# Loading a quantized bias over 128 partitions instead of 32, in a DMA-fed linear layer

## Chip, cores and metric

The kernel runs on one core of one Trainium2 chip. The metric is the device time of one execution in microseconds (us). A profile is of one execution; its span runs from the first to the last instruction.

## What is computed

A linear layer with a residual, whose weight and bias are the stored ones plus a weighted sum of 32 quantized tables (N = 32, IN = OUT = 1024, 2048 tokens, all float32 or int32):

```python
dW = jnp.einsum('i,ijk->jk', scale * wscale, wq.astype(f32)) + jnp.dot(scale, wzp.astype(f32))
W = weight + dW
db = jnp.einsum('i,ij->j', scale * bscale, bq.astype(f32)) + jnp.dot(scale, bzp.astype(f32))
b = bias + db
return jnp.einsum('bsi,oi->bso', x, W) + b      # and x is added to this
```

The quantized weights `wq` are 32 tables of 1024x1024 int32, 134 MB in all. The quantized bias `bq` is 32 rows of 1024 int32, 128 KB.

## The kernel before

The work is cut into 16 units of 64 output rows. For each unit, 8 ring tiles of 1 MB come in through SP's queue (L168); the ring has 5 slots, and a tile's transfer is issued when DVE has consumed the tile five before it. A tile holds four tables at once, one to every fourth partition, so DVE adds a tile with one operation whose scalar is a column of `coef_f` (L253). A unit starts from `stage`, the 64 rows of the stored weight (L174, for unit 0 L414), into which POOL has added the residual's diagonal.

When a unit is summed, PE folds the four partitions of a group (`add_w`, L301), ACT adds the zero point's term and takes it out of PSUM, PE turns it (`turn_w`, L310), and PE multiplies all tokens with it (L362); the products are turned back and go into `y`. The turned `x` lies in `xT`, made at the start by PE and ACT from `y` as 16 tiles (L279, L423). The last unit works in half banks and its results go out in four stores (L182).

The small inputs come through ACT's queue at the start (L410 to L419). Three rows of 32 numbers make `coef_row`, which PE spreads over all partitions (L273, ahead of the fifth tile of x); DVE makes `coef_f` and `zp_sum` of it. For the bias, three columns of 32 numbers (`b_coef`, `bscale_col`, `zp_col`), the 32 rows of `bq` and the bias row are loaded into 33 partitions. DVE dequantizes them ahead of ring tile 4 (`bias_rows`, L229 to L235), and PE makes the bias as a column for each unit, in both halves of the partitions, with 32 products of 33 rows (L287); ACT takes it out (L426). `bq_rows` and `b_rows` lie in the half of `W` that unit 1 uses, so DVE waits for `b_done` ahead of ring tile 8, the first of unit 1 (L244). PE runs these products between the turns of x and `add_w(0)`.

Of the kernel before, what the change touches and what calls it, by code (L numbers as in the profile page):

```python
# [5 lines left out]
ALU = mybir.AluOpType  # L6
# [3 lines left out]
I32 = mybir.dt.int32  # L10

P = 128
H = P // 2
F = 4
# [6 lines left out]
def cond_linear_residual(nc: bass.Bass, x, scale, wq, wscale, bq, bscale, zp, weight, bias, out):  # L21
# [20 lines left out]
    with ctx:  # L42
# [23 lines left out]
        coef_f = sb("coef_f", [P, NF])  # L66
        zp_terms = sb("zp_terms", [1, N])
        zp_sum = sb("zp_sum", [P, 1])
        bscale_col = sb("bscale_col", [N, 1])
        zp_col = sb("zp_col", [N, 1], I32)  # L70
        zp_colf = sb("zp_colf", [N, 1])
        b_coef = sb("b_coef", [N + 1, 1])
        b_col = sb("b_col", [P, UNITS])

        acc = ctx.enter_context(nc.psum_tensor("acc", [P, Q, BANK], F32))
# [5 lines left out]
        stage_loaded = sem("stage_loaded")  # L81
        coefs_loaded = sem("coefs_loaded")
        bias_loaded = sem("bias_loaded")

        stage_zeroed = sem("stage_zeroed")
        zeroed = sem("zeroed")
# [25 lines left out]
        block = ctx.enter_context(nc.Block())  # L112


        b_rows = W[0:N + 1, 1, 0:OUT]
        bq_rows = W[0:N, 1, OUT:2 * OUT].bitcast(I32)

        coef = acc[:, Q - 1, 0:N + 1]

        def x_turn(t):  # L120
            return turn[:, t % 2 * 2:t % 2 * 2 + 2, :].rearrange("p s f -> p (s f)")
# [85 lines left out]
        @block.vector  # L207
        def _(dve):
            dve.wait_ge(picked, F)
            nc.vector.reduce_sum(fold[:, :], pick[:, :, :].rearrange("p a c -> p c a"), axis=AX.X).then_inc(setup, 1)  # L210
            nc.vector.reduce_sum(group[:, :], pick[:, :, :], axis=AX.X).then_inc(setup, 1)

            dve.wait_ge(coefs_loaded, 3 * 16)
            nc.vector.tensor_tensor(coef_row[:, 0:N], scale_row[:, :], wscale_row[:, :], ALU.mult).then_inc(row_ready, 1)
            nc.vector.tensor_tensor(zp_terms[:, :], scale_row[:, :], zp_row[:, :], ALU.mult).then_inc(setup, 1)
            dve.wait_ge(setup, 3)
            nc.vector.reduce_sum(coef_row[:, N:N + 1], zp_terms[:, :], axis=AX.X).then_inc(row_ready, 1)
            dve.wait_ge(coef_spread, 1)

            nc.vector.tensor_scalar(coef_f[:, :], coef[:, 0:NF], group[:, 0:1], None, ALU.mult).then_inc(coef_ready, 1)  # L220
            nc.vector.tensor_copy(zp_sum[:, :], coef[:, N:N + 1]).then_inc(setup, 1)
            for a in range(1, F):
                dve.wait_ge(coef_ready, a)
                nc.vector.scalar_tensor_tensor(
                    out=coef_f[:, :], in0=coef[:, a * NF:(a + 1) * NF], scalar=group[:, a:a + 1], in1=coef_f[:, :],
                    op0=ALU.mult, op1=ALU.add).then_inc(coef_ready, 1)
            dve.wait_ge(coef_ready, F)

            def bias_rows():  # L229
                dve.wait_ge(bias_loaded, 5 * 16)  # L230
                nc.vector.memset(b_coef[N:N + 1, :], 1.0).then_inc(b_rows_ready, 1)
                nc.vector.tensor_copy(zp_colf[:, :], zp_col[:, :]).then_inc(setup, 1)
                dve.wait_ge(setup, 5)
                nc.vector.tensor_scalar(b_rows[0:N, :], bq_rows[:, :], bscale_col[:, 0:1], zp_colf[:, 0:1],  # L234
                                        ALU.mult, ALU.add).then_inc(b_rows_ready, 1)  # L235

            for t in range(UNITS * NF):
                u, i = t // NF, t % NF
                part = W[:, u % 2, :]
                if i == 0:  # L240
                    dve.wait_ge(resid_added, 2 * (u + 1))
                    if u == 1:

                        dve.wait_ge(b_done, 1)  # L244
                    if u >= 2:

                        dve.wait_ge(w_added, u - 1)
                if t == RING - 1:
                    bias_rows()
                dve.wait_ge(tile_loaded[t % RING], 16 * (t // RING + 1))  # L250
                if i:
                    dve.wait_ge(summed, t)
                nc.vector.scalar_tensor_tensor(  # L253
                    out=part, in0=ring[:, t % RING, :], scalar=coef_f[:, i:i + 1],
                    in1=part if i else stage[:, :], op0=ALU.mult, op1=ALU.add).then_inc(summed, 1)

            dve.wait_ge(w_added, UNITS + 1)
            dve.wait_ge(setup, 5)
            nc.vector.tensor_scalar(last_folded(1), last_added(1), zp_sum[:, 0:1], None, ALU.add).then_inc(half_folded, 1)
            dve.wait_ge(w_turned, UNITS + 1)  # L260
            nc.vector.tensor_copy(last_WT(1), last_w_turned(1)).then_inc(half_ready, 1)

            for q in range(Q):
                dve.wait_ge(y_turned, (UNITS - 1) * PAIRS + q + 1)
                nc.vector.tensor_copy(last_y(q), last_turned(q)).then_inc(banks_free, 1)  # L265

        @block.tensor
        def _(pe):
            pe.wait_ge(ident_ready, 1)
            for t in range(TT):  # L270
                if t == X_TILE:
                    pe.wait_ge(row_ready, 3)
                    nc.tensor.matmul(coef, ones_row[:, :], coef_row[:, :], start=True, stop=True).then_inc(coef_spread, 1)  # L273
                if t % X_TILE == 0:
                    pe.wait_ge(x_loaded[t // X_TILE], 16)
                if t >= 2:
                    pe.wait_ge(xT_ready, t - 1)
                for k in range(KT):
                    mm = nc.tensor.transpose(x_turn(t)[:, k * P:(k + 1) * P],  # L279
                                             y[:, t, k * P:(k + 1) * P], ident[:, :])  # L280
                mm.then_inc(x_turned, 1)

            pe.wait_ge(b_rows_ready, 2)
            for u in range(UNITS):

                for p0 in range(0, P, H):
                    mm = nc.tensor.matmul(acc[p0:p0 + H, 0, u:u + 1], b_rows[:, u * H:(u + 1) * H], b_coef[:, :],  # L287
                                          start=True, stop=True)
            mm.then_inc(b_done, 1)
            pe.wait_ge(xT_ready, TT)  # L290
            pe.wait_ge(setup, 1)
# [111 lines left out]
        def _(act):  # L403
            def row(v):
                return v.rearrange("(a n) -> a n", a=1)

            def column(v):
                return v.rearrange("(n a) -> n a", a=1)

            act.dma_start(scale_row[:, :], row(scale)).then_inc(coefs_loaded, 16)  # L410
            act.dma_start(wscale_row[:, :], row(wscale)).then_inc(coefs_loaded, 16)
            act.dma_start(zp_row[:, :], row(zp)).then_inc(coefs_loaded, 16)
            act.wait_ge(stage_zeroed, 1)
            act.dma_start(stage[0:P:F, :], paired_rows(weight[0:H, :])).then_inc(stage_loaded, 16)  # L414
            act.dma_start(b_coef[0:N, :], column(scale)).then_inc(bias_loaded, 16)
            act.dma_start(bscale_col[:, :], column(bscale)).then_inc(bias_loaded, 16)
            act.dma_start(zp_col[:, :], column(zp)).then_inc(bias_loaded, 16)
            act.dma_start(bq_rows[:, :], bq).then_inc(bias_loaded, 16)
            act.dma_start(b_rows[N:N + 1, :], row(bias)).then_inc(bias_loaded, 16)  # L419

            for t in range(TT):
                act.wait_ge(x_turned, t + 1)
# [79 lines left out]
```

## Time and profile before

| what | us |
|---|---|
| time, median of 3 runs | 381.82 (381.68 to 381.94) |
| the profiled execution: time | 381.75 |
| the profiled execution: span | 379.5 |
| DVE busy | 306.5 (81% of the span) |
| PE busy | 300.1 (79%) |
| ACT busy, POOL busy | 74.6, 32.6 |
| moved by DMA | 155.58 MB, mean 410 GB/s |

The profiled execution took 381.75 us, of which 2.25 us lie outside its span. Busy time is an average over the whole span; which engine sets the end is read from the slices, the chain of waits and the windows.

### The profile page before, as it was taken

Reading aid. Unit: us, or ns where it says so; the run is one execution under the profiler, and the core shown is the slowest. Engines: PE = TensorE matmul, PEld = TensorE weight load, DVE = VectorE, ACT = ScalarE, POOL = GpSimd, SP = SyncE. Lnnn points to the kernel's source line nnn. Section 1 sums busy time; section 2 is a strip of 40 time slices with the busy share of each in tenths; the row PEclk is TensorE's granted clock in tenths of the full one; section 3 lists DMA queues with packets and bytes.
Section 4 is the critical chain, followed back from the end, with each engine's and each line's share of the span. In section 5 each row is a group of like instructions: output and inputs, shape, how many; then the busy total and the mean of one; then the engine's idle time right before and its main releaser. Section 6 shows DMA issues by size and latency. Waiting matters only on the chain.

```text
span 379.5 us, 3922 instructions
## 1 busy us (share of the span) xinstructions
PE 300.1 (79%) x1614; PEld 124.6 (33%) x1614; DVE 306.5 (81%) x147; ACT 74.6 (20%) x114; POOL 32.6 (9%) x45
## 2 busy tenths in 40 slices
PE   0980369996969696978969695969599797979996
PEld 0970323332323231323223232323143333323463
DVE  1018998989989898989898998989798989899701
ACT  1681010303021120212120302112020203021210
POOL 3000002020100202020202010010202020200000
PEclk9997559999999999999999999999989898989999
DMA  8999999999999999999999999999999999999993
GB/s 326 398 417 421 422 422 421 421 421 421 422 421 421 421 423 421 419 424 418 422 421 422 421 421 421 419 420 421 421 423 423 421 421 421 420 421 420 419 402 119
DMA packets 24169, 155.58 MB, mean 410 GB/s; under 512 B 2615, under 2 KB 4663, under 8 KB 6744
## 3 DMA queue, kind: packets, MB, share of 16 engines
q1 hardware_dynamic: 23904, 154.94, 98.7%
q10 hardware_dynamic: 248, 0.40, 0.3%
q8 instruction: 13, 0.21, 0.2%
q14 instruction: 4, 0.03, 0.0%
HBM read 146.94 MB, written 8.39 MB: 409 GB/s over the span
## 4 chain that ended last, share of the span: by engine, by line
DMA 64%; DVE 23%; PE 10%; issue 1%; SPq 1%; ACT 0%; DVEq 0%; ACTq 0%
DMA ring<-_itok_Bx4096x_dram 64%; DVE W L253 23%; PE acc L394 4%; PE acc L362 4%; PE acc L317 1%; SPq L168 1%; PE acc L326 1%; PE turn L301 0%; SPq L162 0%; PE acc L381 0%; PE turn L335 0%; PE turn L310 0%; ACT WT L440 0%; ACT yT L473 0%; PE turn L346 0%
## 5 line engine op out<-in xcount | busy, mean ns | idle before, releaser
L253 DVE SCALAR_TENSOR_TENSOR W<-ring,coef_f,W 128x2048 f32<-128x2048 int32 x112 | 263.4, 2351 | 24.7 <-DMA ring<-_itok_Bx4096x_dram 13.9
L362 PE MATMUL acc<-xT,WT 128*64 128x512 f32 x960 | 211.2, 598 | 4.3 <-ACT WT L440 4.2
L362 PEld LDWEIGHTS acc<-xT,WT 128*64 128x64 f32 x960 | 68.5, 138 | 137.5 <-issue 130.7
L445 ACT ACTIVATE yT<-acc,b_col 128x512 f32<-128x512 f32 x30 | 20.6, 687 | 189.0 <-PE acc L362 189.0
L301 PE MATMUL turn<-W,fold 128*32 128x512 f32 x120 | 19.5, 727 | 47.3 <-DVE W L253 47.3
L205 POOL TENSOR_TENSOR stage<-stage,pick 128x32 f32<-128x32 f32 x32 | 29.2, 932 | 298.5 <-DMA stage<-in_L_cond_weight_dram 298.5
L253 DVE SCALAR_TENSOR_TENSOR W<-ring,coef_f,stage 128x2048 f32<-128x2048 int32 x16 | 37.6, 2352 | 14.1 <-DMA ring<-_itok_Bx4096x_dram 14.0
L279 PE MATMUL turn<-ident,y 128*128 128x128 f32 x128 | 17.8, 299 | 10.7 <-DMA y<-in_x_dram 10.0
L301 PEld LDWEIGHTS turn<-W,fold 128*32 128x32 f32 x120 | 2.4, 110 | 59.6 <-DVE W L253 53.4
L434 ACT ACTIVATE folded<-turn,zp_sum 128x512 f32<-128x512 f32 x15 | 10.3, 687 | 57.2 <-PE turn L301 57.2
L317 PE MATMUL acc<-ident,yT 128*128 128x128 f32 x120 | 21.2, 305 | 0.0
L317 PEld LDWEIGHTS acc<-ident,yT 128*128 128x128 f32 x120 | 15.5, 158 | 14.8 <-issue 13.9
L279 PEld LDWEIGHTS turn<-ident,y 128*128 128x128 f32 x128 | 15.8, 154 | 12.3 <-issue 8.9
L423 ACT COPY xT<-turn 128x1024 f32<-128x1024 f32 x16 | 15.6, 1014 | 6.8 <-PE turn L279 6.8
L450 ACT COPY y<-acc 128x512 f32<-128x512 f32 x30 | 16.2, 598 | 0.0
L394 PE MATMUL acc<-xT,WT 128*64 128x256 f32 x128 | 14.5, 381 | 0.0
L310 PE MATMUL turn<-ident,folded 128*128 128x128 f32 x60 | 11.9, 331 | 3.1 <-ACT folded L434 3.1
L265 DVE COPY y<-acc 128x256 f32<-128x256 f32 x4 | 1.7, 424 | 14.8 <-PE acc L381 14.8
L440 ACT COPY WT<-turn 128x512 f32<-128x512 f32 x15 | 9.4, 627 | 13.4 <-PE turn L310 13.4
L287 PE MATMUL acc<-b_coef,W 33*64 33x1 f32 x64 | 3.6, 243 | 10.4 <-DVE W L234 10.4
L394 PEld LDWEIGHTS acc<-xT,WT 128*64 128x64 f32 x128 | 8.9, 137 | 4.7 <-issue 0.3
L310 PEld LDWEIGHTS turn<-ident,folded 128*128 128x128 f32 x60 | 7.8, 166 | 7.8 <-ACT folded L434 7.2
(39 smaller groups left out, 24.1 us busy)
## 6 DMA issues: line engine op xcount, KB each, us to landing
ring<-_itok_Bx4096x_dram SPq DMA_DIRECT2D x128, 1024.0 KB, 10.6
y<-in_x_dram SPq DMA_DIRECT2D x4, 2048.0 KB, 15.2
out_dram<-y SPq DMA_DIRECT2D x1, 7168.0 KB, 25.3
stage<-in_L_cond_weight_dram SPq DMA_DIRECT2D x15, 256.0 KB, 10.0
out_dram<-y SPq DMA_DIRECT2D x4, 256.0 KB, 2.9
stage<-in_L_cond_weight_dram ACTq DMA_DIRECT2D x1, 256.0 KB, 7.1
W<-in_itok_Bx_dram ACTq DMA_DIRECT2D x1, 128.0 KB
scale_row<-in_condB_scale_dram ACTq DMA_DIRECT2D x1, 0.1 KB
```

The lines of the kernel that those rows point to most:

```text
L205: nc.gpsimd.tensor_tensor(diag, diag, pick[:, 0, :], ALU.add).then_inc(resid_added, 1)
L253: nc.vector.scalar_tensor_tensor(out=part, in0=ring[:, t % RING, :], scalar=coef_f[:, i:i + 1], in1=part if i else stage[:, :], op0=ALU.mu ...
L279: mm = nc.tensor.transpose(x_turn(t)[:, k * P:(k + 1) * P], y[:, t, k * P:(k + 1) * P], ident[:, :])
L301: mm = nc.tensor.matmul(turn[j * G:(j + 1) * G, u % 2, :], fold[:, :], rows[:, j // 2, :, :], start=True, stop=True)
L310: mm = nc.tensor.transpose(turn[:, 2 + u % 2, m * P:(m + 1) * P], folded[:, m * P:(m + 1) * P], ident[:, :])
L317: mm = nc.tensor.transpose(acc[:, bank(u, b), t * P:(t + 1) * P], yT[:, b, t * P:(t + 1) * P], ident[:, :])
L362: mm = nc.tensor.matmul(acc[h * H:(h + 1) * H, bank(u, b), :], WT[:, u % 2, k, :], xT[:, k, at:at + BANK], start=(k == 0), stop=(k == KT - 1))
L394: mm = nc.tensor.matmul(acc[h * H:(h + 1) * H, last_bank(q), 0:BANK // 2], WT[:, (UNITS - 1) % 2, k, :], xT[:, k, at:at + BANK // 2], star ...
L423: nc.scalar.copy(xT[:, :, t * P:(t + 1) * P], x_turn(t).rearrange("k (j p) -> k j p", p=P)).then_inc(xT_ready, 1)
L434: nc.scalar.activation(folded[:, :], turn[:, u % 2, :], ACT.Identity, bias=zp_sum[:, 0:1]).then_inc(w_folded, 1)
L445: nc.scalar.activation(yT[:, b, :], acc[:, bank(u, b), :], ACT.Identity, bias=b_col[:, u:u + 1]).then_inc(yT_ready, 1)
L450: nc.scalar.copy(y_bank(u, b), as_bank(u, b)).then_inc(banks_free, 1)
```

## The change

`bq` comes as 128 runs of 256 columns, one to a partition: partition 4n + f holds columns 256f to 256f + 255 of row n. The three column loads are gone; `bscale` comes as one more row, ahead of the stage load. DVE repeats each of the three rows four times (`b_spread`), and PE spreads them with three products of one row over all partitions. DVE takes the three columns out (`b_cols`), makes `b_coef` by the mask `group`, and dequantizes 128x256. For each unit and half, PE now adds two products: one of 128 rows with the column of `b_coef` that the unit's quarter needs, and one of one row for the stored bias, which lies in the second half of `W`'s first partition.

```diff
         coef_f = sb("coef_f", [P, NF])
         zp_terms = sb("zp_terms", [1, N])
         zp_sum = sb("zp_sum", [P, 1])
-        bscale_col = sb("bscale_col", [N, 1])
-        zp_col = sb("zp_col", [N, 1], I32)
-        zp_colf = sb("zp_colf", [N, 1])
-        b_coef = sb("b_coef", [N + 1, 1])
+        bscale_row = sb("bscale_row", [1, N])
+        b_spread = sb("b_spread", [1, 3, N, F])
+        b_cols = sb("b_cols", [P, 3])
+        b_coef = sb("b_coef", [P, F])
         b_col = sb("b_col", [P, UNITS])
 
         acc = ctx.enter_context(nc.psum_tensor("acc", [P, Q, BANK], F32))
...
         stage_loaded = sem("stage_loaded")
         coefs_loaded = sem("coefs_loaded")
         bias_loaded = sem("bias_loaded")
+        bscale_loaded = sem("bscale_loaded")
 
         stage_zeroed = sem("stage_zeroed")
         zeroed = sem("zeroed")
...
         block = ctx.enter_context(nc.Block())
 
 
-        b_rows = W[0:N + 1, 1, 0:OUT]
-        bq_rows = W[0:N, 1, OUT:2 * OUT].bitcast(I32)
+
+        BC = OUT // F
+        b_rows = W[:, 1, 0:BC]
+        bq_rows = W[:, 1, BC:2 * BC].bitcast(I32)
+        bias_row = W[0:1, 1, OUT:2 * OUT]
 
         coef = acc[:, Q - 1, 0:N + 1]
+        b_spread_to = acc[:, Q - 1, 2 * N:2 * N + 3]
 
         def x_turn(t):
             return turn[:, t % 2 * 2:t % 2 * 2 + 2, :].rearrange("p s f -> p (s f)")
...
             nc.vector.tensor_tensor(zp_terms[:, :], scale_row[:, :], zp_row[:, :], ALU.mult).then_inc(setup, 1)
             dve.wait_ge(setup, 3)
             nc.vector.reduce_sum(coef_row[:, N:N + 1], zp_terms[:, :], axis=AX.X).then_inc(row_ready, 1)
+            dve.wait_ge(bscale_loaded, 16)
+            for i, row in enumerate((scale_row, bscale_row, zp_row)):
+                nc.vector.tensor_copy(b_spread[:, i, :, :],
+                                      row[:, :].rearrange("p (n f) -> p n f", f=1).to_broadcast([1, N, F])
+                                      ).then_inc(row_ready, 1)
             dve.wait_ge(coef_spread, 1)
 
             nc.vector.tensor_scalar(coef_f[:, :], coef[:, 0:NF], group[:, 0:1], None, ALU.mult).then_inc(coef_ready, 1)
...
             dve.wait_ge(coef_ready, F)
 
             def bias_rows():
-                dve.wait_ge(bias_loaded, 5 * 16)
-                nc.vector.memset(b_coef[N:N + 1, :], 1.0).then_inc(b_rows_ready, 1)
-                nc.vector.tensor_copy(zp_colf[:, :], zp_col[:, :]).then_inc(setup, 1)
+
+                nc.vector.tensor_copy(b_cols[:, :], b_spread_to).then_inc(setup, 1)
                 dve.wait_ge(setup, 5)
-                nc.vector.tensor_scalar(b_rows[0:N, :], bq_rows[:, :], bscale_col[:, 0:1], zp_colf[:, 0:1],
+                nc.vector.tensor_scalar(b_coef[:, :], group[:, :], b_cols[:, 0:1], None, ALU.mult).then_inc(b_rows_ready, 1)
+                dve.wait_ge(bias_loaded, 2 * 16)
+                nc.vector.tensor_scalar(b_rows, bq_rows, b_cols[:, 1:2], b_cols[:, 2:3],
                                         ALU.mult, ALU.add).then_inc(b_rows_ready, 1)
 
             for t in range(UNITS * NF):
...
             pe.wait_ge(ident_ready, 1)
             for t in range(TT):
                 if t == X_TILE:
-                    pe.wait_ge(row_ready, 3)
+                    pe.wait_ge(row_ready, 6)
+                    for i in range(3):
+                        nc.tensor.matmul(b_spread_to[:, i:i + 1], b_spread[:, i, :, :].rearrange("p n f -> p (n f)"),
+                                         ones_row[:, 0:1], start=True, stop=True)
                     nc.tensor.matmul(coef, ones_row[:, :], coef_row[:, :], start=True, stop=True).then_inc(coef_spread, 1)
                 if t % X_TILE == 0:
                     pe.wait_ge(x_loaded[t // X_TILE], 16)
...
             pe.wait_ge(b_rows_ready, 2)
             for u in range(UNITS):
 
+                f, at = u * H // BC, u * H % BC
                 for p0 in range(0, P, H):
-                    mm = nc.tensor.matmul(acc[p0:p0 + H, 0, u:u + 1], b_rows[:, u * H:(u + 1) * H], b_coef[:, :],
-                                          start=True, stop=True)
+                    nc.tensor.matmul(acc[p0:p0 + H, 0, u:u + 1], b_rows[:, at:at + H], b_coef[:, f:f + 1],
+                                     start=True, stop=False)
+                    mm = nc.tensor.matmul(acc[p0:p0 + H, 0, u:u + 1], bias_row[:, u * H:(u + 1) * H], ones_row[:, 0:1],
+                                          start=False, stop=True)
             mm.then_inc(b_done, 1)
             pe.wait_ge(xT_ready, TT)
             pe.wait_ge(setup, 1)
...
             def row(v):
                 return v.rearrange("(a n) -> a n", a=1)
 
-            def column(v):
-                return v.rearrange("(n a) -> n a", a=1)
-
             act.dma_start(scale_row[:, :], row(scale)).then_inc(coefs_loaded, 16)
             act.dma_start(wscale_row[:, :], row(wscale)).then_inc(coefs_loaded, 16)
             act.dma_start(zp_row[:, :], row(zp)).then_inc(coefs_loaded, 16)
+            act.dma_start(bscale_row[:, :], row(bscale)).then_inc(bscale_loaded, 16)
             act.wait_ge(stage_zeroed, 1)
             act.dma_start(stage[0:P:F, :], paired_rows(weight[0:H, :])).then_inc(stage_loaded, 16)
-            act.dma_start(b_coef[0:N, :], column(scale)).then_inc(bias_loaded, 16)
-            act.dma_start(bscale_col[:, :], column(bscale)).then_inc(bias_loaded, 16)
-            act.dma_start(zp_col[:, :], column(zp)).then_inc(bias_loaded, 16)
-            act.dma_start(bq_rows[:, :], bq).then_inc(bias_loaded, 16)
-            act.dma_start(b_rows[N:N + 1, :], row(bias)).then_inc(bias_loaded, 16)
+            act.dma_start(bq_rows, bq.rearrange("n (f k) -> (n f) k", f=F)).then_inc(bias_loaded, 16)
+            act.dma_start(bias_row, row(bias)).then_inc(bias_loaded, 16)
 
             for t in range(TT):
                 act.wait_ge(x_turned, t + 1)
```

On ACT, which issues the small loads, the queue's start reads before:

```order
L410 DMA scale_row<-in_condB_scale_dram 1x32
L411 DMA wscale_row<-in_condB_wscale_dram 1x32
L412 DMA zp_row<-in__lenS_dram 1x32
L414 DMA stage<-in_L_cond_weight_dram 32x2048
L415 DMA b_coef<-in_condB_scale_dram 32x1
L416 DMA bscale_col<-in_condB_bscale_dram 32x1
L417 DMA zp_col<-in__lenS_dram 32x1
L418 DMA W<-in_itok_Bx_0_255_dram 32x1024
L419 DMA W<-in_L_cond_bias_dram 1x1024
```

and with the change (`in_itok_Bx_0_255` is `bq`):

```order
L424 DMA scale_row<-in_condB_scale_dram 1x32
L425 DMA wscale_row<-in_condB_wscale_dram 1x32
L426 DMA zp_row<-in__lenS_dram 1x32
L427 DMA bscale_row<-in_condB_bscale_dram 1x32
L429 DMA stage<-in_L_cond_weight_dram 32x2048
L430 DMA W<-in_itok_Bx_0_255_dram 128x256
L431 DMA W<-in_L_cond_bias_dram 1x1024
```

The three loads of 32x1 are gone, one of 1x32 stands ahead of the stage, and the bias rows go to 128 partitions.

On DVE, from the first ring tiles to tile 8, before:

```order
L253 SCALAR_TENSOR_TENSOR W<-ring,coef_f,W 128x2048 x3
L231 MEMSET b_coef 1x1
L232 CAST zp_colf<-zp_col 32x1
L234 TENSOR_SCALAR W<-W,bscale_col,zp_colf 32x1024
L253 SCALAR_TENSOR_TENSOR W<-ring,coef_f,W 128x2048 x4
```

and with the change:

```order
L264 SCALAR_TENSOR_TENSOR W<-ring,coef_f,W 128x2048 x3
L241 COPY b_cols<-acc 128x3
L243 TENSOR_SCALAR b_coef<-group,b_cols 128x4
L245 TENSOR_SCALAR W<-W,b_cols 128x256
L264 SCALAR_TENSOR_TENSOR W<-ring,coef_f,W 128x2048 x4
```

The place is the same, ahead of ring tile 4; the long operation has a quarter of the columns. Three copies of 128 numbers in one partition stand earlier, ahead of `coef_f`.

On PE, from its start to the first fold, the 32 bias products before:

```order
L279 MATMUL turn<-ident,y 128x128 x32
L273 MATMUL acc<-coef_row,ones_row 128x33
L279 MATMUL turn<-ident,y 128x128 x96
L287 MATMUL acc<-b_coef,W 64x1 x32
L301 MATMUL turn<-W,fold 32x512 x4
```

and the first rows with the change, of which the last two repeat until there are 32 pairs:

```order
L293 MATMUL turn<-ident,y 128x128 x32
L285 MATMUL acc<-ones_row,b_spread 128x1 x3
L287 MATMUL acc<-coef_row,ones_row 128x33
L293 MATMUL turn<-ident,y 128x128 x96
L302 MATMUL acc<-b_coef,W 64x1
L304 MATMUL acc<-ones_row,W 64x1
```

Three products are added ahead of the fifth tile of x, and the bias takes 64 products instead of 32.

## Rows read from the trace of the kernel before

**Rows 1.** The page's 40 slices of the span: GB/s that the DMA engines moved in each

```profile
GB/s 326 398 417 421 422 422 421 421 421 421 422 421 421 421 423 421 419 424 418 422 421 422 421 421 421 419 420 421 421 423 423 421 421 421 420 421 420 419 402 119
```

**Rows 2.** Windows: us, busy time of each engine (count), granted PE clock, DMA share, GB/s

```profile
12.00:17.00 5.00, 5.00 (x37) 4.41 (x35) 0.94 (x5) 3.85 (x4) 0.00 (x0) 1.00 1.00 374
17.00:27.00 10.00, 8.23 (x67) 7.15 (x67) 0.00 (x0) 8.23 (x10) 0.00 (x0) 1.00 0.99 420
```

**Rows 3.** The page's DMA queue of ACT, whole span: packets, MB, share of 16 engines

```profile
q10 hardware_dynamic: 248, 0.40, 0.3%
```

**Rows 4.** DMA queues between 13 and 16 us, columns as in rows 3

```profile
DMA packets 135, 1.06 MB, mean 354 GB/s; under 512 B 47, under 2 KB 47, under 8 KB 78
...
q1 hardware_dynamic: 68, 0.93, 90.4%
q10 hardware_dynamic: 67, 0.13, 12.8%
```

**Rows 5.** DMA queues between 17 and 22 us

```profile
q1 hardware_dynamic: 146, 2.13, 100.0%
```

**Rows 6.** ACT's DMA queue between 9 and 12 us: column loads, four bytes a piece

```profile
q10 hardware_dynamic: 79, 0.00, 1.5%
```

**Rows 7.** ACT's DMA queue between 3 and 8 us: weight stage, 8 KB a piece

```profile
q10 hardware_dynamic: 36, 0.24, 11.3%
```

**Rows 8.** SP's DMA queue between 376.6 and 379.5 us: last stores, 512 B a piece

```profile
q1 hardware_dynamic: 1056, 0.52, 62.1%
```

**Rows 9.** Timeline, 0 to 28 us: start, us, engine line op out<-in xcount [idle <-releaser]

```profile
7.88 0.18 DVE L214 TENSOR_TENSOR coef_row<-scale_row,wscale_row 1x32 f32<-1x32 f32 x1 [3.28 <-DMA zp_row<-in__lenS_dram]
...
14.72 0.41 PE L273 MATMUL acc<-coef_row,ones_row 1*128 1x33 f32 x2
...
27.12 2.35 DVE L253 SCALAR_TENSOR_TENSOR W<-ring,coef_f,stage 128x2048 f32<-128x2048 int32 x1 [10.95 <-DMA ring<-_itok_Bx4096x_dram]
```

**Rows 10.** Timeline, 37 to 53 us

```profile
37.98 0.06 DVE L231 MEMSET b_coef<- 1x1 f32 x1
...
38.25 0.80 DVE L234 TENSOR_SCALAR W<-W,bscale_col,zp_colf 32x1024 f32<-32x1024 int32 x1
38.98 9.75 DVE L253 SCALAR_TENSOR_TENSOR W<-ring,coef_f,W 128x2048 f32<-128x2048 int32 x4
...
48.72 2.35 DVE L253 SCALAR_TENSOR_TENSOR W<-ring,coef_f,stage 128x2048 f32<-128x2048 int32 x1
```

**Rows 11.** The page's costliest groups: PE's bias products | busy, mean ns | idle before

```profile
L287 PE MATMUL acc<-b_coef,W 33*64 33x1 f32 x64 | 3.6, 243 | 10.4 <-DVE W L234 10.4
```

**Rows 12.** The page's DMA issues: ring tiles and last stores, us from issue to landing

```profile
ring<-_itok_Bx4096x_dram SPq DMA_DIRECT2D x128, 1024.0 KB, 10.6
...
out_dram<-y SPq DMA_DIRECT2D x4, 256.0 KB, 2.9
```

**Rows 13.** The chain that ended last, in order of time: start us, us, what

```profile
324.01 10.78 DMA ring<-_itok_Bx4096x_dram
...
337.23 1.88 PE turn L301 x8
...
357.53 1.00 PE turn L335 x16
```

**Rows 14.** DVE's timeline late in the span

```profile
270.67 4.84 DVE L253 SCALAR_TENSOR_TENSOR W<-ring,coef_f,W 128x2048 f32<-128x2048 int32 x2 [1.92 <-DMA ring<-_itok_Bx4096x_dram]
...
291.18 4.83 DVE L253 SCALAR_TENSOR_TENSOR W<-ring,coef_f,W 128x2048 f32<-128x2048 int32 x2 [0.76 <-DMA ring<-_itok_Bx4096x_dram]
...
339.86 17.15 DVE L253 SCALAR_TENSOR_TENSOR W<-ring,coef_f,W 128x2048 f32<-128x2048 int32 x7
```

**Rows 15.** DMA queues between 262 and 276 us: the blocks of instructions

```profile
q8 instruction: 1, 0.02, 0.5%
```

**Rows 16.** Windows, columns as in rows 2: unit 14's turn and unit 2's

```profile
337.20:341.70 4.50, 4.20 (x22) 2.17 (x22) 4.19 (x2) 1.40 (x3) 0.00 (x0) 0.62 1.01 419
89.80:93.10 3.30, 2.78 (x22) 1.47 (x22) 3.15 (x2) 1.41 (x3) 0.00 (x0) 1.00 1.01 417
```

## The prediction

> **What bounds the kernel.** I read the slices first. From the third slice to the thirty-eighth the DMA engines move 417 to 424 GB/s [rows 1]. The reader is to see two things: the rate is flat, so nothing there slows the stream for long, and the first two slices lie below it. The chain that ended last says the same of the path. Its last long piece on a transfer is a ring tile that starts at 324.01 us and takes 10.78; from then on it goes over DVE and PE to the end [rows 13]. So whatever shortens the stream of transfers ahead of 334.8 us moves the end by as much, and what PE, DVE or ACT do early is paid for only if the stream runs dry or the last units come later.
>
> Where in the early slices is time lost? The windows show it: 374 GB/s from 12 to 17 us beside 420 from 17 to 27, at a full DMA share in both [rows 2]. The engines were busy, but a byte took longer. Split by queue, SP's transfers (the x rows) moved 0.93 MB from 13 to 16 us in 90.4% of 16 engines, while ACT's queue moved 0.13 MB, which is the size of the bias rows [rows 4]. Between 17 and 22 us SP's queue moved 2.13 MB in 100% [rows 5]. In engine time that is 0.904 x 3 x 16 = 43.4 us, or 46.7 us a MB, against 80 us, or 37.6 us a MB.
>
> **The change, part by part.** *The bias rows go to 128 partitions.* While the 32 rows landed, SP's packets took 0.93 x (46.7 - 37.6) = 8.5 engine-us more than elsewhere, 0.53 us for each of 16 engines. The rows' own packets took 0.128 x 48 = 6.1 engine-us for 0.13 MB, 1.2 more than at 37.6 a MB, at most 0.08 us each [rows 4, 5]. The rate alone gives 5 x (1 - 374/420) = 0.55 us [rows 2]. The weight stage, 32 partitions too but every fourth one, shows no such loss: 0.24 MB in 0.113 x 80 = 9.0 engine-us is 37.7 us a MB [rows 7]. So the loss goes with 32 neighbouring partitions, not with few pieces or ACT's queue, and I take the 0.53 us as gone. The bounds are 0 (it has another cause and stays) and 0.61.
>
> The Trainium skill ("SBUF — State Buffer", section "Door 1: The DMA port swizzle (why `[64,N]` ≈ `[32,N]`)") says that partitions 0 to 31 reach only 8 of the memory's 16 DMA ports, and gives 218 GB/s for them against 436 for all. As an estimate from that page, 0.13 MB would lose 0.13/218 - 0.13/436 = 0.3 us and the sum below would be 381.4. The trace shows more, 0.53 us, and agrees in its direction.
>
> *The pieces get smaller.* 128 pieces of 1 KB replace 32 of 4 KB. The trace has 512-byte pieces: 1024 of them, with their landing signals, took 0.621 x 2.9 x 16 = 28.8 engine-us, 28 ns each [rows 8]; and 8 KB pieces, 29 in 9.0 engine-us, 0.31 us each [rows 7]. A line between the two gives 47 ns for 1 KB and 160 for 4 KB, so 128 x 47 - 32 x 160 = 0.9 engine-us, 0.05 us more. The bounds are 0.03 and 0.10.
>
> *Three column loads go.* They are 96 pieces of four bytes and their landing signals. ACT's queue had 248 packets [rows 3]; without 32 of the stage, 32 of the bias rows and the bias itself, at most 183 are tiny. A tiny one takes 0.015 x 48 / 79 = 9 ns [rows 6]. That is 0.05 to 0.10 us of each engine; I take 0.08. The new row `bscale_row` is one piece of 128 bytes.
>
> *DVE and PE early.* DVE's three copies of 128 numbers, some 0.2 us each by the row operation at 7.88, come after that point and hold `coef_f` back by under 1.5 us with the wait for one more row. PE's three spreading products are like the one at 14.72, 0.41 us each, so 1.2 us ahead of `coef_f`. What hides both is the first ring tile: DVE sat idle for 10.95 us until it landed at 27.12 [rows 9]. At ring tile 4 the bias operations fill 37.98 to 38.98 before, of which 0.80 is the long one; with a quarter of its columns and two small ones the new three take 0.6 to 1.2 us [rows 10]. If they were longer, the queued ring tiles would cover it: a tile takes 10.6 us from issue to landing, a lone small store 2.9, so some 7.7 us of transfers stand in line [rows 12].
>
> *PE's bias products double.* 64 records took 3.6 us, 56 ns each [rows 11]; 128 take 7.2. They would run from about 38.2 (the stream 0.56 us earlier, DVE a little quicker) to 45.4, and DVE waits for them ahead of tile 8, at 48.72 before and some 47.8 now [rows 10]. That leaves 2.2 us; the same cover serves `add_w(0)`. The tail after 334.8 us is unchanged.
>
> **The sum.** 0.53 + 0.08 - 0.05 = 0.56 us off the profiled execution's 381.75, so 381.2. That execution lies 0.07 us under the median of 381.82, of which 381.2 is 0.16% less. With all bounds at one end the sum is 381.1, at the other 381.8. About 0.2%, here 0.76 us (381.06), is what a measurement of this kernel can tell from no change.
>
> **Rivals.** *The loss stays.* If the slow stretch comes from reading the bias rows from one small region, or simply from two queues with work, then 128 pieces change nothing there and the rest cancels: 381.8. For it, the trace shows the stretch, not its cause; against it, the stage, read the same way on the same queue, lost nothing [rows 7]. The Trainium skill ("DMA: Bandwidth & Descriptors", section "Why small descriptors are slow (HBM only)") holds that each small piece pays a fixed overhead, which speaks against cutting rows finer; the 28 ns of the 512-byte pieces agree, and the cost is in the sum.
>
> *The end catches a better phase.* In unit 14's turn the granted clock is 0.62, most of it at 1.2 GHz of 2.4, and PE takes 4.5 us; in unit 2's it is 1.00 and 3.3 us [rows 16]. With the stream shifted, PE's idle stretches shift too, and the clock may stay up. Of the 1.2 us DVE lets through little: its last sum ends at 339.86 + 17.15 = 357.01 and PE begins the last fold at 357.53 [rows 13, 14]. So 0.5 us more, 380.7. A relative of it: at 270.67 DVE waited 1.92 us for a tile instead of the usual 0.76 [rows 14], as a block of instructions was loaded that took 0.005 x 14 x 16 = 1.1 engine-us [rows 15]. The added products shift these blocks. If that one then costs nothing the time is 380.0; if one more falls so, 382.4.
>
> *PE's pairs run in series.* Each pair adds twice into the same column. If the second waited for the first and every record took its full 243 ns [rows 11], the products would take 128 x 0.243 = 31.1 us, to 69.3, and hold DVE at tile 8 for 21.5 us. Of that 7.7 are covered; the DMA engines would stand still for 13.8: 395.0, slower. It decides from (47.8 + 7.7 - 38.2) / 128 = 135 ns a record. Against it, the records overlapped more than fourfold before.
>
> **How the numbers follow.** The forecast has 0.62; near its lower bound, with a little noise, it passes 381.06, and I put 0.10 of the 0.62 there. The loss that stays has 0.17. The better phase, 380.7 or 380.0, has 0.16, one more costly block 0.03, the pairs in series 0.02. Faster is 0.10 + 0.16 = 0.26. Slower by over 0.2% is the series case and half of the costly block, rounded to 0.04. Within 0.2% is 0.70. The range holds the forecast, the loss that stays and the nearer part of the better phase: 380.6 to 381.9.
>
> **What would show it.** Right: ACT's queue has about 200 packets; no window between 5 and 25 us falls much under 420 GB/s; the first ring tile lands about 0.55 us before 27.1 and the chain's last wait for a ring tile ends as much before 334.8; the bias products end before DVE reaches tile 8. Wrong: a window of 370 GB/s while the bias rows land, wherever that now is; DVE idle ahead of tile 8; or an early gain that the late units no longer show.

## The result and the profile after

| | us |
|---|---|
| before, median of 5 runs on the same chip | 381.68 (381.34 to 381.94) |
| after, median of 5 runs | 387.37 (387.30 to 388.05) |
| ratio, with its 95% interval | 1.0155 (1.0143 to 1.0166) |
| the profiled execution of after: time, span | 387.34, 385.2 |

The change made the kernel 5.7 us slower. The prediction, 381.2 with a range up to 381.9, was wrong, and in its sign.

The slices of the changed kernel answer to [rows 1]:

```profile
GB/s 326 426 420 422 422 342 256 400 398 424 420 422 421 423 420 422 421 419 422 420 421 414 425 420 421 421 420 419 422 422 414 423 422 419 423 421 419 418 415 127
```

The second slice rose from 398 to 426, so the slow stretch at the start is gone. But the sixth and seventh slices, about 48 to 67 us, fell from 422 and 421 to 342 and 256. The windows, with the columns of [rows 2], narrow both places down:

```profile
12.00:17.00 5.00, 5.00 (x39) 4.78 (x38) 0.94 (x5) 3.12 (x4) 0.00 (x0) 1.00 1.01 429
...
46.00:54.00 8.00, 8.00 (x55) 7.61 (x55) 1.94 (x1) 0.00 (x0) 0.00 (x0) 0.50 1.01 420
54.00:62.00 8.00, 6.34 (x35) 4.05 (x34) 4.44 (x2) 1.48 (x3) 0.00 (x0) 0.50 0.34 136
62.00:74.00 12.00, 11.96 (x42) 4.05 (x44) 11.48 (x6) 0.69 (x1) 1.97 (x2) 0.75 1.01 415
74.00:82.00 8.00, 7.60 (x44) 2.97 (x40) 7.69 (x5) 1.96 (x4) 0.00 (x0) 1.00 1.00 363
```

From 12 to 17 us the DMA engines moved 429 GB/s instead of 374. From 54 to 62 us their share was 0.34: they stood still, for lack of free ring slots. At 421 GB/s this costs 8 x (1 - 136/421) = 5.4 us. From 74 to 82 us the share is full again and yet only 363 GB/s moved, another 8 x (1 - 363/421) = 1.1 us.

Why no slot was free stands in DVE's timeline, which answers to [rows 10], and PE's beside it:

```profile
37.63 0.41 DVE L245 TENSOR_SCALAR W<-W,b_cols 128x256 f32<-128x256 int32 x1
37.95 4.80 DVE L264 SCALAR_TENSOR_TENSOR W<-ring,coef_f,W 128x2048 f32<-128x2048 int32 x2
43.11 4.83 DVE L264 SCALAR_TENSOR_TENSOR W<-ring,coef_f,W 128x2048 f32<-128x2048 int32 x2 [0.36 <-DMA ring<-_itok_Bx4096x_dram]
57.45 2.35 DVE L264 SCALAR_TENSOR_TENSOR W<-ring,coef_f,stage 128x2048 f32<-128x2048 int32 x1 [9.51 <-PE acc L304]
```

```profile
38.09 0.37 PE L302 MATMUL acc<-b_coef,W 128*64 128x1 f32 x2 [9.30 <-DVE W L245]
38.40 0.36 PE L304 MATMUL acc<-ones_row,W 1*64 1x1 f32 x2
38.69 0.38 PE L302 MATMUL acc<-b_coef,W 128*64 128x1 f32 x2
38.99 0.36 PE L304 MATMUL acc<-ones_row,W 1*64 1x1 f32 x2
39.29 0.38 PE L302 MATMUL acc<-b_coef,W 128*64 128x1 f32 x2
```

DVE finished tile 7 at 47.94 us and then sat idle for 9.51 us, released by PE's last one-row product. A product (two records) starts every 0.30 us, 150 ns a record where the prediction had 56. The 64 products end at about 57.4 instead of 45.4. In the page's groups, which answer to [rows 11], the two lines of a pair read:

```profile
L302 PE MATMUL acc<-b_coef,W 128*64 128x1 f32 x64 | 12.0, 257 | 9.3 <-DVE W L245 9.3
...
L304 PE MATMUL acc<-ones_row,W 1*64 1x1 f32 x64 | 11.7, 249 | 0.0
```

The mean of one record hardly grew, from 243 to 257 and 249 ns. What grew is the busy time of 64, from 3.6 to 12.0 and 11.7 us: the records overlap less. Busy time beside the mean of one shows this, the mean alone doesn't.

Lost are 5.4 and 1.1 us. Without them the kernel would be at 387.34 - 6.5 = 380.8, some 0.9 below before. So the load step gained, and the question is why alternate products cost so much.

### The profile page after: what moved, and what is told of

Its sections match the earlier page's. It is cut to its first block, busy times and chain, and to the rows that moved or that the text cites. A ratio compares the mean times of both kernels' runs of the same rounds, so it can differ in the third digit from the quotient of the medians.

```text
span 385.2 us, 4063 instructions
## 1 busy us (share of the span) xinstructions
PE 324.1 (84%) x1684; PEld 142.7 (37%) x1684; DVE 306.3 (80%) x150; ACT 74.5 (19%) x114; POOL 32.6 (8%) x45
## 4 chain that ended last, share of the span: by engine, by line
DMA 52%; DVE 29%; PE 15%; issue 2%; SPq 1%; DVEq 0%; ACT 0%; ACTq 0%
DMA ring<-_itok_Bx4096x_dram 52%; DVE W L264 29%; PE acc L379 4%; PE acc L411 4%; PE acc L302 3%; PE acc L304 2%; PE acc L334 1%; SPq L173 1%; PE acc L343 0%; SPq L167 0%; PE acc L398 0%; PE turn L327 0%; PE turn L318 0%; PE turn L352 0%; DVEq L263 0%
## 5 line engine op out<-in xcount | busy, mean ns | idle before, releaser
L264 DVE SCALAR_TENSOR_TENSOR W<-ring,coef_f,W 128x2048 f32<-128x2048 int32 x112 | 263.3, 2351 | 22.0 <-DMA ring<-_itok_Bx4096x_dram 10.6
L379 PE MATMUL acc<-xT,WT 128*64 128x512 f32 x960 | 214.1, 604 | 3.6 <-ACT WT L452 3.6
L379 PEld LDWEIGHTS acc<-xT,WT 128*64 128x64 f32 x960 | 69.0, 140 | 139.6 <-issue 133.1
L318 PE MATMUL turn<-W,fold 128*32 128x512 f32 x120 | 22.1, 817 | 31.9 <-DVE W L264 31.9
L334 PE MATMUL acc<-ident,yT 128*128 128x128 f32 x120 | 23.6, 331 | 0.0
L334 PEld LDWEIGHTS acc<-ident,yT 128*128 128x128 f32 x120 | 16.7, 168 | 17.1 <-issue 16.3
L302 PE MATMUL acc<-b_coef,W 128*64 128x1 f32 x64 | 12.0, 257 | 9.3 <-DVE W L245 9.3
L302 PEld LDWEIGHTS acc<-b_coef,W 128*64 128x64 f32 x64 | 9.3, 207 | 10.0 <-DVE W L245 9.5
L304 PE MATMUL acc<-ones_row,W 1*64 1x1 f32 x64 | 11.7, 249 | 0.0
```

The costliest lines, as they stand in the source:

```text
L264: nc.vector.scalar_tensor_tensor(out=part, in0=ring[:, t % RING, :], scalar=coef_f[:, i:i + 1], in1=part if i else stage[:, :], op0=ALU.mu ...
L302: nc.tensor.matmul(acc[p0:p0 + H, 0, u:u + 1], b_rows[:, at:at + H], b_coef[:, f:f + 1], start=True, stop=False)
L304: mm = nc.tensor.matmul(acc[p0:p0 + H, 0, u:u + 1], bias_row[:, u * H:(u + 1) * H], ones_row[:, 0:1], start=False, stop=True)
L318: mm = nc.tensor.matmul(turn[j * G:(j + 1) * G, u % 2, :], fold[:, :], rows[:, j // 2, :, :], start=True, stop=True)
L334: mm = nc.tensor.transpose(acc[:, bank(u, b), t * P:(t + 1) * P], yT[:, b, t * P:(t + 1) * P], ident[:, :])
L379: mm = nc.tensor.matmul(acc[h * H:(h + 1) * H, bank(u, b), :], WT[:, u % 2, k, :], xT[:, k, at:at + BANK], start=(k == 0), stop=(k == KT - 1))
```

## Experiments

Three explanations fit 150 ns a record. First, PE pays for each change between a product of 128 rows and a product of one row. Second, the two products of a pair add into the same column and wait for each other, as the prediction's series rival had it. Third, every product with a new `b_coef` column costs more than before, whatever stands beside it.

**All products of a kind together.** The 32 products of 128 rows run first, then the 32 of one row:

```diff
-                                     start=True, stop=False)
-                    mm = nc.tensor.matmul(acc[p0:p0 + H, 0, u:u + 1], bias_row[:, u * H:(u + 1) * H], ones_row[:, 0:1],
-                                          start=False, stop=True)
+                                     start=True, stop=True)
+            for u in range(UNITS):
+                for p0 in range(0, P, H):
+                    mm = nc.tensor.matmul(acc[p0:p0 + H, 0, UNITS + u:UNITS + u + 1], bias_row[:, u * H:(u + 1) * H],
+                                          ones_row[:, 0:1], start=True, stop=True)
```

> The changed kernel, with the bias products in another order: the 32 of 128 rows first, then the 32 of one row, these into 16 columns of their own, which nothing adds (the stored bias is left out of the result). In the changed kernel 128 records took 19.2 us, 150 ns each, and DVE waited 9.5 us for them at tile 8. Theory 1 (each change between products of 128 rows and of one row costs): one change instead of 63, 56 to 110 ns a record, 7 to 14 us in all, no wait or a short one at tile 8, 381.2 us. Theory 2 (the second product waits for the first in the same column): no such pair, 7 us, 381.2 us. Theory 3 (each new product takes 0.3 us whatever its neighbour): 19.2 us and 387.3 us.

Measured: 380.72 us (380.60 to 380.98) beside 381.63 for before, ratio 0.9977 (0.9968 to 0.9986). The groups of the stretch from 37 to 58 us:

```profile
L302 PE MATMUL acc<-b_coef,W 128*64 128x1 f32 x64 | 3.6, 246 | 8.6 <-DVE W L245 8.6
L306 PE MATMUL acc<-ones_row,W 1*64 1x1 f32 x64 | 3.6, 241 | 0.0
```

The same number of products of the same sizes takes 7.2 us, 56 ns a record. The price belongs to the order, not to the products. The third explanation falls.

**The same rows in both products of a pair.** The second product also reads 128 rows, and adds into the same column as the first:

```diff
-                    mm = nc.tensor.matmul(acc[p0:p0 + H, 0, u:u + 1], bias_row[:, u * H:(u + 1) * H], ones_row[:, 0:1],
+                    mm = nc.tensor.matmul(acc[p0:p0 + H, 0, u:u + 1], b_rows[:, at:at + H], ident[:, P - 1:P],
```

> The changed kernel, with the second product of each pair made of 128 rows too (the bias rows again, times another column), so that all 64 products have 128 rows and pairs still add into one column; the stored bias is left out of the result. Theory 1 (the change of rows costs): no change is left, 7 us, 381.2 us. Theory 2 (same column): 19.2 us, 387.3 us. Theory 3 (each product): 19.2 us, 387.3 us.

Measured: 380.70 (380.55 to 381.02), ratio 0.9977 (0.9968 to 0.9986). PE's timeline:

```profile
38.18 0.39 PE L302 MATMUL acc<-b_coef,W 128*64 128x1 f32 x4 [9.69 <-DVE W L245]
38.42 0.36 PE L304 MATMUL acc<-ident,W 128*64 128x1 f32 x4
38.63 0.38 PE L302 MATMUL acc<-b_coef,W 128*64 128x1 f32 x4
```

The timeline groups four records now, and a group starts every 0.21 to 0.24 us. The second add into a column doesn't wait.

**The one-row product in a column of its own.** The pairs still alternate, but no column is added to twice:

```diff
-                                     start=True, stop=False)
-                    mm = nc.tensor.matmul(acc[p0:p0 + H, 0, u:u + 1], bias_row[:, u * H:(u + 1) * H], ones_row[:, 0:1],
-                                          start=False, stop=True)
+                                     start=True, stop=True)
+                    mm = nc.tensor.matmul(acc[p0:p0 + H, 0, UNITS + u:UNITS + u + 1], bias_row[:, u * H:(u + 1) * H], ones_row[:, 0:1],
+                                          start=True, stop=True)
```

> The changed kernel, with the product of one row put into a column of its own, right behind the product of 128 rows as before; nothing adds the two (the stored bias is left out of the result). Theory 1 (the change of rows costs): 63 changes as before, 150 ns a record, 19.2 us, 387.3 us. Theory 2 (same column): 7 us, 381.2 us. Theory 3 (each product): 19.2 us, 387.3 us.

Measured: 387.77 (387.57 to 387.99), ratio 1.0163 (1.0147 to 1.0178). The pairs cost what they cost after the change, 12.0 and 11.7 us, and DVE waits 9.51 us at tile 8. With the run before, this rules out the same column from both sides.

**Only the products of 128 rows:**

```diff
-                    nc.tensor.matmul(acc[p0:p0 + H, 0, u:u + 1], b_rows[:, at:at + H], b_coef[:, f:f + 1],
-                                     start=True, stop=False)
-                    mm = nc.tensor.matmul(acc[p0:p0 + H, 0, u:u + 1], bias_row[:, u * H:(u + 1) * H], ones_row[:, 0:1],
-                                          start=False, stop=True)
+                    mm = nc.tensor.matmul(acc[p0:p0 + H, 0, u:u + 1], b_rows[:, at:at + H], b_coef[:, f:f + 1],
+                                          start=True, stop=True)
```

> The changed kernel without the 32 products of one row (the stored bias is left out of the result): 64 records. Theories 1 and 2: 3.6 us at 56 ns a record; theory 3: 9.6 us, still ahead of DVE at tile 8. By all three no wait at tile 8, so the time shows what the loads alone give: 0.56 us off before, 381.2 us, if that part of the sum was right; 381.7 if the slow stretch of transfers cost the end nothing.

Measured: 380.75 (380.56 to 380.91), ratio 0.9978 (0.9969 to 0.9987). The window from 38 to 45 us:

```profile
38.00:45.00 7.00, 3.58 (x64) 3.50 (x64) 6.55 (x4) 0.17 (x1) 2.41 (x2) 0.50 1.02 426
```

The 64 records take 3.58 us as before, at a granted clock of 0.50 (1.2 GHz). The clock was 0.50 in the alternating products too, so it doesn't make the difference.

**How many rows make a change.** Two versions of the second run, whose second product reads 97 rows or 64:

```diff
-                    mm = nc.tensor.matmul(acc[p0:p0 + H, 0, u:u + 1], bias_row[:, u * H:(u + 1) * H], ones_row[:, 0:1],
+                    mm = nc.tensor.matmul(acc[p0:p0 + H, 0, u:u + 1], b_rows[0:97, at:at + H], ident[0:97, P - 1:P],
```

> The changed kernel with the second product of each pair made of 97 rows of the bias rows instead of one row; the stored bias is left out of the result. If any change in the number of rows costs: 19.2 us for the bias, 387.5 us. If only a change of the array's division costs (97 rows need all of it, as 128 do): 7 us, 380.8 us.

> The same with 64 rows in the second product; the stored bias is left out of the result. If any change in the number of rows costs, or a change of the array's division (64 rows fit into half of it): 19.2 us for the bias, 387.5 us. If only the step to the smallest division does, or one row is slow: 7 us, 380.8 us.

Measured: 380.76 (380.57 to 381.48), ratio 0.9978 (0.9968 to 0.9988), with 97 rows, and 387.97 (387.51 to 388.24), ratio 1.0161 (1.0145 to 1.0178), with 64. The groups from 37 to 58 us, with 97 rows:

```profile
L302 PE MATMUL acc<-b_coef,W 128*64 128x1 f32 x64 | 6.1, 246 | 9.1 <-DVE W L245 9.1
L304 PE MATMUL acc<-ident,W 97*64 97x1 f32 x64 | 6.0, 245 | 0.0
```

and with 64:

```profile
L302 PE MATMUL acc<-b_coef,W 128*64 128x1 f32 x64 | 11.9, 256 | 9.0 <-DVE W L245 9.0
L304 PE MATMUL acc<-ident,W 64*64 64x1 f32 x64 | 11.7, 251 | 0.0
```

Where records of both lines overlap each other, as they do with 97 rows, the two busy times count the same stretch twice: together the 128 records kept PE busy for 6.95 us from 38 to 45 us, and for 6.92 us when grouped. So 97 rows beside 128 cost nothing, and 64 cost as much as one row. It isn't any change of the number of rows, and not the single row. The Trainium skill ("TensorEngine Tiling (Array Packing)", section "Available Configurations") lists tiles of 128, 64 and 32 rows, and its section "Key Properties" says that a change of the tiling mode drains TensorE. The trace agrees with that division: 97 rows fit only a tile of 128, 64 rows and one row fit a smaller one, and each change costs 0.30 - 0.11 = 0.19 us a product here, at a granted clock of 0.50. No run here shows the mode itself. That products of 64 rows or of one run in another mode, and that a drain is what costs, is argued from the page; the runs show the price, and that it begins somewhere between 64 and 97 rows.

**Ten products instead of 64.** The bias comes as 16 rows of 64, which PE turns with one product of 16 rows in each half; four products of 128 rows then add four columns each. Nothing is left out:

```diff
-        bias_row = W[0:1, 1, OUT:2 * OUT]
+        bias_units = W[0:UNITS, 1, 2 * BC:2 * BC + H]
...
+            for p0 in range(0, P, H):
+                by_quarter = acc[p0:p0 + H, 0, 0:UNITS].rearrange("p (f a) -> p a f", f=F)
+                nc.tensor.matmul(acc[p0:p0 + H, 0, 0:UNITS], bias_units, ident[0:UNITS, 0:UNITS],
+                                 start=True, stop=False)
+                for a in range(BC // H):
+                    mm = nc.tensor.matmul(by_quarter[:, a, :], b_rows[:, a * H:(a + 1) * H], b_coef[:, :],
+                                          start=False, stop=(a == BC // H - 1))
...
-            act.dma_start(bias_row, row(bias)).then_inc(bias_loaded, 16)
+            act.dma_start(bias_units, bias.rearrange("(u h) -> u h", h=H)).then_inc(bias_loaded, 16)
```

> The changed loads with fewer bias products, nothing left out: the stored bias comes as 16 rows of 64 and PE turns it into the columns with one product of 16 rows for each half; four products of 128 rows with four columns each add the rest. 10 products instead of 64, with 3 changes of rows. Theory 1 (the change of rows costs): 20 records of 56 ns and 3 drains, under 3 us, no wait at tile 8, the time of the runs without that wait, 380.7 us, faster than before by 0.9. Theory 3 is out by then; it would also give 380.7.

Measured: 380.81 (380.40 to 381.88), ratio 0.9981 (0.9972 to 0.9990): 0.9 us faster than before and 6.6 faster than after. PE's timeline shows the whole bias:

```profile
38.16 0.39 PE L300 MATMUL acc<-ident,W 16*64 16x16 f32 x2 [9.56 <-DVE W L245]
38.48 1.02 PE L303 MATMUL acc<-b_coef,W 128*64 128x4 f32 x8
39.42 0.39 PE L300 MATMUL acc<-ident,W 16*64 16x16 f32 x2
39.75 1.01 PE L303 MATMUL acc<-b_coef,W 128*64 128x4 f32 x8
```

It ends at 40.8 us, where the alternating pairs ended at 57.4.

**Was it the 32 neighbouring partitions?** To the kernel of ten products a useless load is added, 32 rows of 4 KB once more, to partitions 0 to 31 or to every fourth partition (`0:P:F`), for which DVE waits as for the others:

```diff
+            act.dma_start(W[0:N, 1, OUT:2 * OUT].bitcast(I32), bq).then_inc(bias_loaded, 16)
```

> The kernel of ten products, with one more load behind the others that nothing uses: the 32 rows of the quantized bias, 4 KB each, to partitions 0 to 31, as in the kernel before. It is 0.13 MB more, 0.31 us at 421 GB/s. If 32 neighbouring partitions slow the transfers beside them: a window of some 360 GB/s while it lands, 0.5 us on top, 381.5 us. If pieces of 4 KB or the region that is read do it, the same, and the same in its twin with every fourth partition. If neither: 381.0.

> The same as its twin, with the extra rows put to every fourth partition, 0, 4 to 124. If 32 neighbouring partitions slow the transfers: no slow window here, 380.7 and the 0.31 us of its bytes, 381.0. If the pieces of 4 KB or the region that is read do it: 381.5, as the twin.

Measured: 381.71 (381.41 to 382.10), ratio 1.0000 (0.9991 to 1.0009), with the neighbours, and 381.11 (380.83 to 382.51), ratio 0.9992 (0.9982 to 1.0002), with every fourth. The same bytes in the same pieces cost 0.90 us in neighbours and 0.30 spread; 0.13 MB at 421 GB/s is 0.31. The windows from 12 to 17 us, with the neighbours:

```profile
12.00:17.00 5.00, 5.00 (x36) 4.79 (x35) 0.79 (x5) 2.96 (x3) 0.00 (x0) 1.00 1.00 384
```

and with every fourth partition:

```profile
12.00:17.00 5.00, 4.77 (x40) 4.33 (x39) 0.94 (x5) 3.21 (x4) 0.00 (x0) 1.00 0.99 417
```

The neighbours bring the slow stretch back, at a full share. The times of the two versions overlap: seven of the ten spread executions lie below every one with neighbours, three took 381.9 to 382.5. The traces give the difference more directly: ring tile 16 is consumed at 68.73 us with ten products alone, at 69.03 with the spread rows and at 69.53 with the neighbours. So neighbouring partitions are the cause, worth 0.50 us in the traces and 0.60 between the medians.

**How much lateness of PE is covered.** To the ten products, 18 or 24 alternating pairs are added, whose results nothing reads:

```diff
+            for j in range(24):
+                nc.tensor.matmul(acc[0:H, 0, UNITS + j:UNITS + j + 1], b_rows[:, 0:H], b_coef[:, 0:1],
+                                 start=True, stop=True)
+                mm = nc.tensor.matmul(acc[0:H, 0, 4 * UNITS + j:4 * UNITS + j + 1], ones_row[:, 0:H], ones_row[:, 0:1],
+                                      start=True, stop=True)
```

> The kernel of ten products with 18 pairs of products (128 rows, one row) into unused columns behind them: 18 x 0.6 = 10.8 us, so that the bias is done at about 51.3 and DVE waits some 3.3 us at tile 8. If the queued ring tiles cover 3.9 us of such a wait: nothing lost, 380.8, and no window in which the DMA engines stand still. If they cover less, or the wait itself is lost: up to 384.1. The run with 24 pairs lost 4.2 us with a wait of 7.0.

> The kernel of ten products with 24 pairs of products (128 rows, one row) into unused columns behind them, so that the bias is done later: 24 x 0.6 = 14.4 us, to about 54.7, and DVE waits some 6.3 us at tile 8. If the queued ring tiles cover 7.7 us of such a wait, as the prediction had it: 380.7. If they cover 3.9 (what the changed kernel's trace gives: 9.5 us of wait, 5.6 lost): 2.4 us lost, 383.1. If they cover nothing: 387.0.

Measured: 381.55 (381.09 to 382.58), ratio 0.9999 (0.9989 to 1.0009), with 18 pairs, and 385.03 (384.56 to 386.70), ratio 1.0094 (1.0075 to 1.0113), with 24. DVE's wait ahead of tile 8, with 18:

```profile
51.19 2.35 DVE L264 SCALAR_TENSOR_TENSOR W<-ring,coef_f,stage 128x2048 f32<-128x2048 int32 x1 [3.34 <-PE acc L308]
```

and with 24, beside its windows:

```profile
54.99 2.35 DVE L264 SCALAR_TENSOR_TENSOR W<-ring,coef_f,stage 128x2048 f32<-128x2048 int32 x1 [6.97 <-PE acc L308]
```

```profile
54.00:60.00 6.00, 4.30 (x20) 2.02 (x22) 4.80 (x3) 1.48 (x3) 0.00 (x0) 0.50 0.55 205
60.00:66.00 6.00, 6.00 (x22) 1.89 (x20) 5.79 (x3) 0.00 (x0) 2.01 (x2) 0.75 1.03 426
66.00:76.00 10.00, 10.00 (x52) 3.27 (x48) 9.69 (x5) 1.38 (x2) 0.00 (x0) 1.00 1.00 367
```

Without the pairs tile 8 starts at 48.24. With 18 it starts 2.95 us later and no window shows a standstill: covered, except for 0.7 us in the median. Of these, 0.37 lie between 60 and 76 us, where 408 and 415 GB/s moved instead of 419 and 424 without the pairs; the rest I can't place. With 24 it starts 6.75 us later and the DMA engines lose 6 x (1 - 205/421) = 3.1 us, so 3.7 were covered. The changed kernel gives the same: 57.45 - 48.24 = 9.2 us late, 5.4 lost, 3.8 covered. A second slow stretch at a full share follows here too, 66 to 76 us at 367 GB/s, 1.3 us. The two losses, 4.4 us, are about the 4.2 between the medians; the expectation, 383.1, lacked the second, and had 2.4 for the first. The execution in the profile took 386.70, 1.7 above its median. In it DVE begins the last unit at 341.19 us, 4.4 us after the 336.75 of ten products alone, and then waits 1.83 us at 352.74 for a ring tile. What held that tile back stays open.

## Why the prediction was wrong

*The step that failed* is "PE's bias products double": "64 records took 3.6 us, 56 ns each [rows 11]; 128 take 7.2." The 56 ns came from products that all had 33 rows and carried over to products of a kind that stand together (grouped: 7.2 us). They don't carry over to products of 128 rows and of one row that alternate: 128 records took 19.2 us. The row priced a product by its count and shape; its neighbours set the price here. The prediction counted 128 records and never asked in which order they stand, though the rows of the order show it. (Its margin has a slip besides: from 45.4 to 47.8 are 2.4 us, not 2.2; nothing hangs on it.)

*The rival on the slower side*, PE's pairs in series, had the right place, and its point of 135 ns a record lay below the 150 measured. Its mechanism was wrong: the same column costs nothing (380.70 with it, 387.77 without it). Its chance of 0.02 rested on the overlap of records that never alternated.

*The cover was half as long as stated.* "7.7 us of transfers stand in line" came from 10.6 - 2.9 [rows 12], and measured 3.7 to 3.8. The DMA engines did run on for 7.9 us after DVE stopped, until about 55.8. But a slot comes free only when DVE is through with the late tile, 2.35 us after it starts, and the next transfer moved some 1.4 us after that, at about 61.2. So only a wait that is shorter by both is covered in full. 7.9 - 2.35 - 1.4 = 4.15 lies some 0.4 above the measured value, which also counts the first 0.8 us after the standstill, when 307 GB/s moved and not 421.

*The bias rows over 128 partitions*: right in mechanism, and in size as far as the runs can tell. The window rose to 429 GB/s, the neighbours were the cause, worth 0.50 to 0.60 us where the forecast had 0.53. The prediction's estimate of 0.3 from the Trainium skill ("SBUF — State Buffer", section "Door 1: The DMA port swizzle (why `[64,N]` ≈ `[32,N]`)") has the same direction; the runs show more. From 3 to 27 us the traces moved 412 GB/s before and 424 after, 24 x (1 - 412/424) = 0.68 us, where the sum had 0.56.

*All of the gain* came to 0.87 to 0.98 us in the versions without the wait, and the end adds the part that the sum lacks. In the profiled executions DVE's last sum ends at 357.01 us before [rows 14] and at 356.36 with ten products: 0.65, the stream. PE begins the last fold at 357.53 before [rows 13], some 0.5 after that sum, and with ten products right behind it:

```profile
336.58 1.18 PE L317 MATMUL turn<-W,fold 128*32 128x512 f32 x8 [2.52 <-DVE W L264]
356.41 1.07 PE L351 MATMUL turn<-W,fold 128*32 128x256 f32 x16
```

So PE's lag of about 0.4 us is gone too. That is the rival of a better phase, on top of the forecast, at the 380.7 that it gave. The window of unit 14's turn has a granted clock of 0.62 in both, but the clock fell later: in its first microsecond it was 0.57 before and 0.95 here, and the first eight records took 1.88 us before [rows 13] and 1.18 here. Grouped, with the same rows and with 97 rows the clock stays at 1.00 there, PE waits some 0.5 us for DVE ahead of the last fold, and the times are the same within about 0.1 us. The prediction had this rival beside its sum, with 0.16. Why the clock fell later or not at all stays open.

*Column loads, small pieces, DVE and PE early*: no run takes these terms apart. ACT's queue had 202 packets, about 200 were forecast. The bias operations on DVE took 37.30 to 37.95, 0.65 us of the 0.6 to 1.2. The first ring tile was consumed at 27.66, not 0.55 us before 27.12 but 0.54 after; tile 1 then followed at 30.12 without a wait, while before it came at 30.61 [rows 9 for tile 0]. So the stream was ahead by then. A block of instructions was loaded between 27 and 28 us before, when tile 0 had landed, and between 25 and 26 after, ahead of it. That this made tile 0 late is argued; no run moved the block alone.

## What to carry to other kernels

A price per record holds for records that stand beside their like: before products of 128 rows are interleaved with products of few, write down the order in which PE meets them, and group them by their rows (or give all the same) if something waits for the last. When a wait is called covered by queued transfers, take off the time until the late consumer frees its slot and the time until the next transfer moves. A load into 32 neighbouring partitions slowed the other transfers beside it here, and the same load to every fourth partition cost no more than its own bytes; such a place can be found as a window of full DMA share with a low rate.

## What the runs showed of the hardware that was not expected

- Alternate products of 128 rows and of one or 64 rows cost 150 ns a record, 0.30 us a product, at a granted clock of 0.50; products of 128 and 97 rows, or of one kind, some 55.
- 32 pieces of 4 KB to 32 neighbouring partitions take 0.50 to 0.60 us more from the transfers beside them than the same pieces to every fourth partition.
- After a standstill the DMA engines ran at a nearly full share and a low rate for 8 to 10 us: 363 GB/s from 74 to 82 us after the change, 367 from 66 to 76 us with 24 pairs, a further 1.1 and 1.3 us. The version with the one-row product in a column of its own has it too (359 from 70 to 78 us), and the one with 64 rows more weakly (379 from 66 to 74 us). It starts some 5 to 13 us after the transfers resume; with 18 pairs, which had no standstill, the rate stayed at 408 to 424. The cause is open, and no run tried it.
